# The second feed-forward layer's first three batches normed and rounded beside the attention's pairs

### What is the reference?

```python
def _layernorm(x, axis=-1, eps=1e-05): ...
def fp4_quant_dequant(x):              # blocks of 16 along the last dim
    scale = max(max(|xb|) / 6, 1e-12)
    q = _GRID[searchsorted(_MID, |xb / scale|)] * sign(xb) * scale
def _L0_ffn_ref(x, ...):               # fp4_linear quantizes x and w
    h = silu(fp4_linear(x, w_gate)) * fp4_linear(x, w_up)
    return fp4_linear(h, w_down)
x = L0_attn_x                          # (8, 512, 128) f32
x = x + 0.5 * _L0_ffn_ref(_layernorm(x, axis=-1), ...)
x = x + _L0_attn_ref(_layernorm(x, axis=-1), ...)     # 16 heads of 64
x = x + 0.5 * _L0_ffn_ref(_layernorm(x, axis=-1), ...)
x = x + 0.5 * _L1_ffn_ref(_layernorm(x, axis=-1), ...)  # 8 experts, top 2
x = x + _L1_attn_ref(_layernorm(x, axis=-1), ...)       # linear attention, depth 6
x = x + 0.5 * _L1_ffn_ref(_layernorm(x, axis=-1), ...)
```

### What was edited?

The attention stage gets a buffer `ahead` of three batches (12 tiles) and, in VectorE's, ScalarE's and GpSimd's streams, a step `early` in each of 20 periods. Five periods make the statistics of 12 tiles. For each of the three batches, five periods on VectorE take the block maxima, the scales, the ratios and the two roundings; ScalarE centres, scales and squares, GpSimd rescales into `ahead`. The second feed-forward stage transposes its groups 0 and 1 from `ahead`; its statistics of all 32 tiles stay. In both feed-forward stages a silu of one column is called right after the first copy of the transposed input. In the second one the centring of group 2 is divided otherwise around the first units.

The waits on counts that shift by the two groups no longer made in the stage are left out of the diff below.

```diff
+        called = s.sb("called", [P, 1])
...
+        READY = 0 if ahead is None else 2
+        xq_of = lambda g: ahead[:, FIRST[g] * UT * P:(FIRST[g] + SIZES[g]) * UT * P] if g < READY else xq[:]
...
                 ln_stats(nc, ch, mem["x"][:], lnw, True)
                 v.tensor_scalar(shift[:], lnw["mean"][:], -1.0, None, ALU.mult).then_inc(known, 1)
-                norm(0)
-                x_scales(0)
-                x_ratios(0)
-                dve.wait_ge(xr_done, 1)
-                norm(1)
-                x_round(0)
-                x_scales(1)
-                x_ratios(1)
-                x_round(1)
+                if not READY:
+                    norm(0)
+                    x_scales(0)
+                    x_ratios(0)
+                    dve.wait_ge(xr_done, 1)
+                    norm(1)
+                    x_round(0)
+                    x_scales(1)
+                    x_ratios(1)
+                    x_round(1)
...
-                act.wait_ge(known, 1)
-                x_squares(0)
+                if not READY:
+                    act.wait_ge(known, 1)
+                    x_squares(0)
                 x_out(0, 0)
-                x_squares(1)
-                norm(2, 0, GT)
+                nc.scalar.activation(called[:], mem["ident"][:, 0:1], ACT.Silu)
+                if READY:
+                    act.wait_ge(known, 1)
+                    norm(2, 0, 3)
+                else:
+                    x_squares(1)
+                    norm(2, 0, GT)
                 silu_gate(0)
                 for n in range(UNITS):
                     if n == 0:
-                        norm(2, GT, 2 * GT)
+                        norm(2, 3 if READY else GT, GT if READY else 2 * GT)
                     h_squares(n)
                     if n + 1 < UNITS:
...
+                    if n == 0 and READY:
+                        norm(2, GT, 2 * GT)
...
                     last.then_inc(gu_done, 1)
...
-                    pe.wait_ge(xq_done, g + 1)
+                    if g < READY:
+                        pe.wait_ge(mem["ahead_done"], 3)
+                    else:
+                        pe.wait_ge(xq_done, g + 1 - READY)
...
                     for t in range(GT // 2):
                         c = j * HALF + t * P
-                        last = nc.tensor.transpose(turn_x[:, t * P:(t + 1) * P], xq[:, c:c + P], mem["ident"][:])
+                        last = nc.tensor.transpose(turn_x[:, t * P:(t + 1) * P], xq_of(g)[:, c:c + P], mem["ident"][:])
                     last.then_inc(x_turned, 1)
...
+        EARLY = 3
+        early_ln = ln_scratch(s.sb, "early_ln", EARLY * TPB)
+        early_ln["stats"] = mem["x_stats"][:, 0:EARLY * TPB, :]
+        early_shift = s.sb("early_shift", [P, EARLY * TPB])
+        early_xn, early_ratio, early_xg = s.sb("early_xn", [P, TPB, P]), s.sb("early_ratio", [P, SEQ]), s.sb("early_xg", [P, SEQ])
+        early_square = s.sb("early_square", [P, SEQ], BF16)
+        early_amax, early_rs, early_sc = (s.sb(f"early_{n}", [P, SEQ // BLK]) for n in ("amax", "rs", "sc"))
+        KNOWN_AT = 28
+        EARLY_AT = {KNOWN_AT + 7 + 7 * b: b for b in range(EARLY)}
...
+                    b = EARLY_AT.get(g - 6)
+                    if b is not None:
+                        pool.wait_ge(early_xg_done, b + 1)
+                        fp4_rescale(nc, early_xg[:], early_sc[:], ahead[:, b * SEQ:(b + 1) * SEQ]).then_inc(mem["ahead_done"], 1)
...
             def _(dve):
+                early_chain = Chain(dve, early_links)
+
+                def early_stats(quarter):
+                    v, link = nc.vector, early_chain.link
+                    even, odd = early_ln["stats"][:, :, 0:3], early_ln["stats"][:, :, 3:6]
+                    var, y, s2, mean, gap = (early_ln[x][:] for x in ("var", "rstd", "tmp", "mean", "gap"))
+                    if quarter == 0:
+                        v.tensor_tensor(mean, even[:, :, 1], odd[:, :, 1], ALU.add)
+                        v.tensor_tensor(gap, even[:, :, 1], odd[:, :, 1], ALU.subtract)
+                        link(v.scalar_tensor_tensor(out=s2, in0=even[:, :, 2], scalar=P * LN_EPS, in1=odd[:, :, 2], op0=ALU.add, op1=ALU.add))
+                        link(v.tensor_scalar(mean, mean, 0.5, None, ALU.mult))
+                        return
+                    if quarter == 1:
+                        link(v.scalar_tensor_tensor(out=gap, in0=gap, scalar=0.25, in1=gap, op0=ALU.mult, op1=ALU.mult))
+                        link(v.scalar_tensor_tensor(out=var, in0=s2, scalar=1.0 / P, in1=gap, op0=ALU.mult, op1=ALU.add))
+                        link(v.tensor_scalar(y.bitcast(I32), var.bitcast(I32), -0.5, RSQRT_SEED, ALU.mult, ALU.add))
+                        return
+                    link(v.tensor_tensor(s2, y, y, ALU.mult))
+                    link(v.scalar_tensor_tensor(out=s2, in0=s2, scalar=-0.5, in1=var, op0=ALU.mult, op1=ALU.mult))
+                    link(v.scalar_tensor_tensor(out=y, in0=s2, scalar=1.5, in1=y, op0=ALU.add, op1=ALU.mult))
+                    if quarter == 4:
+                        v.tensor_scalar(early_shift[:], mean, -1.0, None, ALU.mult).then_inc(early_known, 1)
+
+                def early(g):
+                    if 0 <= g - KNOWN_AT < 5:
+                        early_stats(g - KNOWN_AT)
+                    flat = early_xn[:].rearrange("p t d -> p (t d)")
+                    if (b := EARLY_AT.get(g)) is not None:
+                        dve.wait_ge(early_xn_done, b + 1)
+                        early_chain.link(nc.vector.tensor_reduce(early_amax[:], flat.rearrange("p (b k) -> p b k", k=BLK), AX.X, ALU.max,
+                                                                 apply_absolute_value=True))
+                    elif (b := EARLY_AT.get(g - 1)) is not None:
+                        if b:
+                            dve.wait_ge(mem["ahead_done"], b)
+                        early_chain.link(nc.vector.tensor_scalar(early_sc[:], early_amax[:], 1.0 / 6.0, 1e-12, ALU.mult, ALU.max))
+                        early_chain.link(nc.vector.reciprocal(early_rs[:], early_sc[:]))
+                    elif EARLY_AT.get(g - 2) is not None:
+                        fp4_ratios(nc, flat, early_rs, early_ratio).then_inc(early_ratio_done, 1)
+                    elif (b := EARLY_AT.get(g - 4)) is not None:
+                        dve.wait_ge(early_square_done, b + 1)
+                        early_chain.link(nc.vector.scalar_tensor_tensor(out=early_ratio[:], in0=early_square[:], scalar=FLOOR, in1=early_ratio[:],
+                                                                        op0=ALU.add, op1=ALU.add))
+                    elif (b := EARLY_AT.get(g - 5)) is not None:
+                        nc.vector.scalar_tensor_tensor(out=early_xg[:], in0=early_square[:], scalar=FLOOR, in1=early_ratio[:],
+                                                       op0=ALU.add, op1=ALU.subtract).then_inc(early_xg_done, 1)
+
...
@@ -834,6 +915,7 @@
                         neg_max(g + 1, 2)
                     if live(g + 2):
                         low(g + 2, 1)
+                    early(g)
                     if live(g + 1):
                         neg_max(g + 1, 3)
                         max_rows(g + 1)
...
+
+                def early(g):
+                    b = EARLY_AT.get(g + 2)
+                    if b is not None:
+                        if b == 0:
+                            act.wait_ge(early_known, 1)
+                        else:
+                            act.wait_ge(early_ratio_done, b)
+                        for t in range(TPB):
+                            c = b * TPB + t
+                            done = nc.scalar.activation(early_xn[:, t, :], mem["x"][:, c, :], ACT.Identity, bias=early_shift[:, c:c + 1])
+                        done.then_inc(early_centred, 1)
+                    b = EARLY_AT.get(g + 1)
+                    if b is not None:
+                        act.wait_ge(early_centred, b + 1)
+                        for t in range(TPB):
+                            c = b * TPB + t
+                            done = nc.scalar.activation(early_xn[:, t, :], early_xn[:, t, :], ACT.Identity, scale=early_ln["rstd"][:, c:c + 1])
+                        done.then_inc(early_xn_done, 1)
+                    b = EARLY_AT.get(g - 3)
+                    if b is not None:
+                        act.wait_ge(early_ratio_done, b + 1)
+                        if b:
+                            act.wait_ge(early_xg_done, b)
+                        nc.scalar.activation(early_square[:], early_ratio[:], ACT.Square, scale=CURVE).then_inc(early_square_done, 1)
                 for g in PERIODS:
                     if live(g):
@@ -888,6 +995,7 @@
                         total_out(g - 1)
                     if 0 <= g < 2 * len(splits):
                         split(*divmod(g, 2))
+                    early(g)
                     if live(g):
                         exp(g, 2)
...
```

(37 more changed lines are left out.)

### What did one profiled run look like?

The page is one execution under the profiler, slowest core; times in us unless marked ns, Lnnn a source line. Parts: engine busy times, 40 slices in busy tenths (PEclk is TensorE's granted clock), DMA queues, the critical chain, the costliest instruction groups (busy, mean ns, idle before and its releaser), DMA issues. The chain is left out here.

```text
span 1976.0 us, 31955 instructions
## 1 busy us (share of the span) xinstructions
PE 1540.4 (78%) x10355; PEld 873.3 (44%) x10355; DVE 1392.9 (70%) x2996; ACT 908.8 (46%) x2231; POOL 1015.7 (51%) x1326
## 2 busy tenths in 40 slices
PE   2775999999999999999957751378569999621886
PEld 1553333333333333333325541155248887510553
DVE  7997777777777777777659963266578888741663
ACT  2543555555554445555435320254158887401551
POOL 1230666666665666565622236455256667265553
PEclk9886999999999999999978955699879999755998
DMA  7000000000000000000000001222300000012225
GB/s 209 1 0 1 17 22 22 22 22 22 22 22 22 22 22 23 22 22 23 23 11 1 0 16 54 72 78 77 105 1 2 2 1 1 7 51 71 83 81 152
DMA packets 90178, 70.50 MB, mean 36 GB/s; under 512 B 16608, under 2 KB 84640, under 8 KB 90016
## 3 DMA queue, kind: packets, MB, share of 16 engines
q1 hardware_dynamic: 81312, 49.57, 9.3%
q0 software_dynamic: 8704, 18.89, 2.8%
HBM read 29.32 MB, written 22.30 MB: 26 GB/s over the span
## 5 line engine op out<-in xcount | busy, mean ns | idle before, releaser
L862 ACT ACTIVATE at_pT<-at_turned 128x512 f32<-128x512 f32 x512 | 277.9, 595 | 330.5 <-PE at_turned L938 330.5
L771 DVE TENSOR_REDUCE at_nmax<-at_score 128x1 f32<-128x512 f32 x512 | 329.3, 685 | 138.8 <-PE at_score L910 138.8
L752 POOL TENSOR_TENSOR m_rows<-m_rows,at_pT 128x512 f32<-128x512 f32 x256 | 319.6, 1270 | 94.0 <-ACT at_pT L862 94.0
L752 POOL TENSOR_TENSOR m_rows<-at_pT 128x512 f32<-128x512 f32 x128 | 160.5, 1276 | 235.8 <-ACT at_pT L862 229.4
L986 PE MATMUL at_pv<-at_pT,at_v 128*64 128x512 f32 x1024 | 261.6, 611 | 0.3 <-DVE at_oT L801 0.3
L1177 POOL DMA_INDIRECT by_token<-m_ysb,m_dest x144 | 138.3, 960 | 148.7 <-DVE m_ysb L1257 112.4
L1171 POOL DMA_INDIRECT by_expert<-m_rows,m_slot x128 | 123.6, 966 | 85.1 <-DVE m_slot L1220 47.3
L1428 PE MATMUL m_h<-m_w,m_x 128*128 x432 | 113.7, 400 | 35.5 <-DVE m_x L1234 16.5
L451 POOL TENSOR_TENSOR f_hq<-f_hg,f_hsc 128x704 f32<-128x704 f32 x32 | 44.4, 1387 | 143.7 <-DVE f_hg L168 143.7
L794 DVE RECIPROCAL m_rows<-m_rows 128x256 f32<-128x256 f32 x64 | 111.5, 1743 | 2.9 <-ACT m_rows L868 2.9
L959 PE MATMUL at_proj<-m_rows 128*128 128x512 f16 x384 | 108.0, 391 | 4.0 <-DVE at_own L818 2.4
(11 more groups left out here) (300 smaller groups left out, 3647.4 us busy)
## 6 DMA issues: line engine op xcount, KB each, us to landing
m_rows<-m_rows SPq DMA_DIRECT2D x512, 32.0 KB
m_xin<-by_expert SPq DMA_DIRECT2D x144, 72.0 KB
m_rows<-by_token SPq DMA_DIRECT2D x32, 256.0 KB, 4.8
by_token<-m_ysb,m_dest POOLq DMA_INDIRECT x144
m_x<-in_x SPq DMA_DIRECT2D x8, 256.0 KB, 4.9
by_expert<-m_rows,m_slot POOLq DMA_INDIRECT x128
out_x<-m_x SPq DMA_DIRECT2D x8, 256.0 KB, 4.1
by_expert<-m_pad SPq DMA_DIRECT2D x18, 72.0 KB
```

The source lines that it names most:

```text
L752: done = nc.gpsimd.tensor_tensor(acc, before, pT[g % 2][:, head, kt, :], ALU.add)
L771: nc.vector.tensor_reduce(nmax[:, head * DH + qt:head * DH + qt + 1], score[head][:], AX.X, ALU.max, negate=True)\
L862: nc.scalar.activation(pT[g % 2][:, head, kt, :], turned[head][:], ACT.Exp).then_inc(exp_done, 1)
```

### What were the times without the change?

| what | value |
|---|---|
| time, median of 3 (lowest to highest) | 1980.02 us (1975.17 to 1981.15) |
| the profiled execution: time, span | 1977.76 us, 1976.0 us |
| mean granted TensorE clock, share of full speed | 0.888 |
| busy share of the span: PE, DVE, ACT, POOL | 78%, 70%, 46%, 51% |
| busy in the 50 us from 900: PE, DVE, ACT, POOL | 50.00, 38.97, 24.83, 31.24 us |
| first and last silu of the second feed-forward stage start at | 1027.52 us, 1133.0 us |
| a 128x512 pass of line 160, 167 or 168 on DVE at the head of that stage | 0.69 us each |
| eight ACT instructions of line 494 (or 499), 128x128 each | 2.43 us |
| line 168 on DVE over 704 columns: least, median, most | 0.891, 0.893, 2.503 us |

### What was predicted before the run?

TensorE, always busy, sets the attention's 12.5 us period; the second feed-forward head waits for normed, rounded input. Gains of 12.5 and 1.3 minus losses of 1 and 6 give about 7 us: 1973 us, range 1966 to 1980.

### Faster or slower?

Run time stayed within half a per cent, down by 0.46%.

| | before | changed |
|---|---|---|
| time, median of 6 (lowest to highest) | 1979.05 us (1975.17 to 1981.15) | 1968.92 us (1965.1 to 1970.55) |
| ratio to the kernel before, 95% interval | | 0.9954 [0.9942, 0.9967] |
| span of the profiled execution | 1976.0 us | 1967.1 us |

What follows compares the result with a forecast made beforehand.

Steps and rivals of the forecast that it cites:

- The head: Start of the second feed-forward stage: first transposition about 11.2 us earlier, table load hidden, together about 12.5 us gained.
- the silu called ahead: Second feed-forward stage: calling a silu early hides its table load, a wait of 1.28 us, behind the matmuls.
- The same silu of one column called ahead in the first feed-forward stage: First feed-forward stage: gains the same 1.3 us of table load.
- 1 us lost by the later centring of the third group: Second feed-forward stage: half of group 2's centring moves behind the next silu; about 1 us delays VectorE, an estimate.
- 6 us given back in the attention, by small steps that wait for GpSimd's additions: Attention: VectorE's steps reading two SBUF tensors wait for GpSimd's additions and hold TensorE back, about 6 us in all.
- The nine passes over two tensors: Attention: ratio and two roundings for three batches, each holding TensorE back by about 0.5 us.
- The five steps of statistics: Attention: the steps making the early statistics cost perhaps 0.3 us each.
- the scales: Attention: among the six steps with one operand, which were to cost nothing.
- The sum: Whole kernel: 12.5 + 1.3 - 1 - 6, about 7 us gained, 1973 us.

### Why was the prediction right, and where its terms were off?

The main cause of the 10.1 us is the second feed-forward stage, which no longer waits for its first two groups to be normed and rounded. It takes 127.7 to 130.9 us in the five traces in which it reads the batches made in the attention, 129.4 in the mean, and 139.5 to 143.0 in the three in which it makes them itself, 141.2 in the mean: 11.7 us. With the batches made ahead and left unused, the kernel took 1.0013 of the time before, in place of 0.9954 and, measured again, 0.9967. Of this the attention gives 6.2 us back, since the 20 small steps put into its periods on VectorE wait for GpSimd. That leaves 5.5 us, and what makes them up to the measured 10.1 is not shown. The stages outside the change move by as much: the two expert stages by 5 and by 10 us among eight traces of the same expert code.

- **The head.** The forecast was that the first transposition starts 11.2 us earlier and that 1.3 us of table load vanish, 12.5 together. The transposition came 11.2 us earlier against the stage's start, and the first product of silu and up 11.6. The table load did vanish from the path, but the first unit's four pairs of matmuls all ran at the lower of TensorE's two clocks (granted clock 0.50, and 1.38 us for the last pair; before, the clock rose during the third pair and the last took 0.76), which took 0.9 us of it back. Behind the head more was gained than the forecast had: the lead was 12.3 us at the second unit, 13.6 from the sixth on and 15.3 at the end of the stage, whose middle ran at a mean granted clock of 0.93 in place of 0.87. In the other four traces in which the stage reads the batches made ahead, the lead at its end was 12.1 to 14.3 us, the 12.1 in the same kernel measured again: how much comes behind the head differs from execution to execution. And the silu called ahead is not what hid the load: with the call left out that first product of silu and up came as early (7.84 against 7.93 us), because ScalarE waits for the matmuls by then. The call was a step that this stage did not need.
- **The same silu of one column called ahead in the first feed-forward stage, forecast at 1.3 us.** This step failed in the changed kernel. The first product of silu and up came 1.6 us earlier, the next 15 kept that, and the stage was 144.5 us long where it had been 144.4. The end took it back: a down projection of 12 matmuls ran 2.90 us in place of 1.61, at a granted clock of 0.50 in place of 0.97. In the changed kernel, from the timeline:

```profile
160.38 2.90 PE L599 MATMUL f_down<-m_wdT,f_hqT 128*128 128x128 f32 x12 [0.61 <-DVE m_x L388]
```

  and the same one in the kernel before:

```profile
161.40 1.61 PE L581 MATMUL f_down<-m_wdT,f_hqT 128*128 128x128 f32 x12 [0.61 <-DVE m_x L383]
```

  The idle time ahead of it is the same; why the clock rose in the one and not in the other is open. The end does not always take it back: of six traces with the call, four have this stage at 144.4 to 145.4 us and two at 142.1 and 142.7, against 144.4 and 143.8 in the two without it. Without the call in either stage the changed kernel took 0.9965 of the time before, against 0.9954 and 0.9967 with it, while in the kernel before the call alone was worth 3.2 us (0.9984 [0.997, 0.9998]).
- **1 us lost by the later centring of the third group.** It did not occur. In the changed kernel ScalarE ended the scaling at 1033.77 us, and the reduction on VectorE that reads it started at 1034.13, right behind VectorE's pass before it (1033.32, 0.89 us long).
- **6 us given back in the attention, by small steps that wait for GpSimd's additions.** The total was right, 6.2 us, and its mechanism was shown: with the same steps put where GpSimd is idle, the passes took 0.68 us in place of 1.50, the attention lost 0.3 us in place of 6.2, and by the ratios the kernel was 5.4 us faster than the changed one on the same chip. The split was off, and that its errors cancel is luck. The nine passes over two tensors were put at 0.5 us each and cost 0.27 to 0.39, 2.8 us in all in place of 4.5: the transposition had 0.3 us to spare behind the maximum, which the forecast named and did not take off. The five steps of statistics were put at 1.5 us and cost 2.6, of which one cost 1.47. And the scales were to cost nothing, since they read one operand: they cost 0.27 us each, 0.8 together.
- **Why one step cost 1.47 us.** Its last operation came just after GpSimd had started its next pair of additions, and waited a second time. The timeline of the changed kernel:

```profile
608.63 0.99 DVE L818 TENSOR_TENSOR at_early_ln_tmp<-at_early_ln_rstd 128x12 f32<-128x12 f32 x1
609.65 0.17 DVE L819 SCALAR_TENSOR_TENSOR at_early_ln_tmp<-at_early_ln_tmp,at_early_ln_var 128x12 f32<-128x12 f32 x1
609.86 0.17 DVE L820 SCALAR_TENSOR_TENSOR at_early_ln_rstd<-at_early_ln_tmp,at_early_ln_rstd 128x12 f32<-128x12 f32 x1
610.04 2.50 POOL L783 TENSOR_TENSOR m_rows<-m_rows,at_pT 128x512 f32<-128x512 f32 x2 [0.45 <-ACT at_pT L944]
610.06 1.28 DVE L822 TENSOR_SCALAR at_early_shift<-at_early_ln_mean 128x12 f32<-128x12 f32 x1
...
612.59 0.33 PE L1027 MATMUL at_sums<-m_ident,at_nmax 128*128 128x128 f32 x1 [1.26 <-DVE at_nmax L852]
```

  The two operations in between ran in GpSimd's gap at 0.17 us. The one at 610.06 stood until the first addition was over, 1.28 us for 12 columns, and TensorE waited 1.26 us for the maximum behind it.
- **The sum.** 7 us were forecast and 10.1 measured, and the second measurement of the same kernel gave 6.6 (a ratio of 0.9967, of 1984.57 us). With the terms as the first profile has them, 11.6 at the head, nothing in the first stage, nothing for the centring and 6.2 given back, the sum is 5.4 us. So the two terms that rest on the early input and on the collisions were right in kind and near in size, and the first stage's 1.3 us is the step that failed. That the total came near is in part luck: 1.0 us that did not occur stood against 0.9 and 1.3 that were too much, and the rest of the 10.1 is within what stages outside the change move from run to run.

### What carries over to other kernels?

An engine's idle time ahead of a wait is not free for every instruction; here VectorE's small steps stood while GpSimd added. Look at what GpSimd is doing in just that stretch, and put a small step of VectorE where GpSimd is idle, even if the gap of the engine itself is shorter there. Moving work out of a head in which all the others wait paid nearly the head's whole length here (11.6 us), and that was worth a loss of 0.3 us in each of some 20 periods. A saving at the head of a stage with pauses on TensorE is not booked until the end of the stage shows it.

### What did the runs show of the hardware?

- While GpSimd adds two SBUF tensors, a VectorE operation with two SBUF inputs stands until the addition is over or nearly so: 0.99 us for 12 columns that take 0.16 alone, 1.50 for 512 that take 0.68. The same held, against the forecast, for operations with a single SBUF input, a tensor_scalar on 32 columns (0.99 us in all three batches, 0.17 where GpSimd is idle) and one on 12 (1.28 against 0.17). It did not hold for the reduction over 512 columns (0.68 us beside an addition and alone), nor for the reciprocal over 256 columns, which takes 1.74 us in all 64 periods (1.740 to 1.753), also in the midst of the additions.

```profile
705.82 2.51 POOL L783 TENSOR_TENSOR m_rows<-at_pT 128x512 f32<-128x512 f32 x2 [3.87 <-ACT at_pT L944]
706.50 1.74 DVE L875 RECIPROCAL m_rows<-m_rows 128x256 f32<-128x256 f32 x1
```

  The Trainium skill, page "SBUF — State Buffer", section "Who interferes with whom", has a pair of ports that VectorE and GpSimd share as an exclusive lock. It says that a VectorE instruction with two SBUF inputs contends with a GpSimd instruction that reads SBUF, that tensor_scalar can contend too, through modes that use both ports, and that tensor_reduce never does on this chip. The traces agree on all three, with 1.50 against 0.68, 0.99 against 0.17 and 0.676 against 0.673 us.
- The steps cost the same to 0.07 us in four traces (355.85 to 355.92 us for the 28 periods), while the second feed-forward stage moved by 3.2 us between two executions of the same kernel (127.7 and 130.9). From 20 us behind its start to 20 us ahead of its end the mean granted clock was 0.93 in the shorter one and 0.87 in the longer: both levels, 1.2 and 2.4 GHz, occur in the stage, in other shares.
- The same 12 matmuls, behind the same 0.61 us of idle time, took 1.61 us at a granted clock of 0.97 in one execution and 2.90 at 0.50 in another.
